# The numbers that one-hots are compared with, moved to PSUM, and forward sums placed anew

**Trace summary.** One profiled execution on the slowest core, in us unless ns is written; L12 is line 12 of the kernel. 1 busy time (PEld: TensorE's weight loads), 2 busy tenths in 40 slices (PEclk: granted clock), 3 DMA queues, 4 the chain that ended last, 5 costly groups with the idle time before them and its releaser, 6 DMA issues.

```text
span 2058.2 us, 28547 instructions
## 1 busy us (share of the span) xinstructions
PE 1943.7 (94%) x8235; PEld 1335.0 (65%) x8235; DVE 1216.6 (59%) x2692; ACT 680.2 (33%) x1470; POOL 997.6 (48%) x967
## 2 busy tenths in 40 slices
PE   7999999999999999999999889999999499999998
PEld 3446544455555555554555566888888488888897
DVE  4999991068888886555787668555558711111111
ACT  2332333333333333333433222222223722222243
POOL 0000001067777777776667777777762024333332
PEclk9999999999999999999999899999997699999999
DMA  8432235466666666666655454333332754544573
GB/s 294 156 143 98 108 153 225 178 191 198 195 197 198 192 192 190 210 200 194 214 159 174 145 159 137 103 101 102 99 90 83 268 164 113 129 112 123 131 197 74
DMA packets 135875, 328.74 MB, mean 160 GB/s; under 512 B 24592, under 2 KB 66864, under 8 KB 134448
## 3 DMA queue, kind: packets, MB, share of 16 engines
q1 hardware_dynamic: 81744, 201.34, 26.9%
q0 software_dynamic: 50688, 123.79, 23.5%
q10 hardware_dynamic: 3296, 1.80, 0.3%
HBM read 198.13 MB, written 128.71 MB: 159 GB/s over the span
## 4 chain that ended last, share of the span: by engine, by line
PE 79%; DVE 7%; DMA 6%; issue 3%; POOL 3%; ACT 1%; DVEq 1%; ACTq 0%; POOLq 0%
PE bank L696 27%; PE bank L789 11%; PE bank L2046 10%; PE bank L2057 9%; PE bank L1975 4%; PE bank L1966 4%; POOL arena L755 3%; PE bank L603 3%; DMA arena<-table_bwd,arena 3%; DMA arena<-table_fwd,arena 2%; DVE arena L854 1%; PE bank L785 1%; PE bank L1876 1%; DVE arena L415 1%; PE bank L786 1%
## 5 line engine op out<-in xcount | busy, mean ns | idle before, releaser
L696 PE MATMUL bank<-arena,work 128*128 128x512 f32 x1600 | 734.8, 596 | 4.2 <-ACT arena L689 1.8
L854 DVE TENSOR_TENSOR arena<-arena,bank 128x257 f32 x880 | 369.7, 420 | 208.1 <-PE bank L789 136.9
L755 POOL DMA_INDIRECT arena<-table_fwd,arena x416 | 424.7, 1021 | 132.9 <-issue 95.7
L755 POOL DMA_INDIRECT arena<-table_bwd,arena x416 | 410.9, 988 | 155.2 <-issue 83.7
L696 PEld LDWEIGHTS bank<-arena,work 128*128 128x128 f32 x1600 | 292.8, 190 | 277.1 <-issue 264.1
L789 PE MATMUL bank<-arena,onehot 128*128 x1344 | 398.0, 392 | 23.6 <-DMA arena<-table_bwd,arena 14.0
L689 ACT ACTIVATE arena<-bank 128x512 f32<-128x512 f32 x400 | 238.1, 595 | 413.8 <-PE bank L696 409.3
L789 PEld LDWEIGHTS bank<-arena,onehot 128*128 128x128 f32 x1344 | 233.7, 192 | 102.1 <-issue 80.2
L1790 ACT ACTIVATE arena<-bank,work 128x256 f32<-128x256 f32 (+1 forms) x280 | 120.6, 431 | 285.5 <-PE bank L2046 278.8
L1582 DVE TENSOR_TENSOR xn<-bank,work 128x256 f32<-128x256 f32 x56 | 23.8, 425 | 321.5 <-PE bank L2057 321.5
L1106 POOL DMA_INDIRECT out<-xn,work x56 | 89.5, 1598 | 249.9 <-DVE xn L199 182.5
(11 more groups left out here) (330 smaller groups left out, 1940.5 us busy)
## 6 DMA issues: line engine op xcount, KB each, us to landing
table_fwd<-arena SPq DMA_DIRECT2D x100, 512.0 KB, 2.6
table_bwd<-arena SPq DMA_DIRECT2D x100, 512.0 KB, 3.2
arena<-in_W SPq DMA_DIRECT2D x35, 1024.0 KB, 5.7
arena<-in_W SPq DMA_DIRECT2D x2, 4096.0 KB, 14.6
arena<-table_fwd,arena POOLq DMA_INDIRECT x416, 3.1
arena<-table_bwd,arena POOLq DMA_INDIRECT x416, 2.8
work<-x_transposed SPq DMA_DIRECT2D x50, 128.0 KB, 3.4
mix_rows<-arena SPq DMA_DIRECT2D x25, 256.0 KB, 2.7
```

What stands on the lines that cost most here:

```text
L696: last = pe.matmul(ps[4 + s % 2][:, :], xT[t % 2][:, k * P:(k + 1) * P], ar(W_off[d] + k * 4096 + c * 512, 512), start=(k == 0), stop=(k = ...
L755: e.indirect_dma_start(msg[m % RING][:, 0:C], None, table[d], bass.IndirectOffsetOnAxis(ap=idx[d][:, j:j + 1], axis=0)).then_inc(s_ga[m % ...
L854: vec.tensor_tensor(to, to, ps[sum_bank(n)][:, 0:W], ALU.add).then_inc(s_ac, 1)
```

**Old kernel.**

| What | us |
|---|---|
| median of 3 runs (lowest, highest) | 2059.49 (2058.22, 2063.22) |
| profiled execution, its own time | 2060.01 |
| span of the profiled execution | 2058.2 |
| TensorE matmuls busy | 1943.7 (94%) |
| GpSimd busy | 997.6 (48%) |
| VectorE busy | 1216.6 (59%) |
| forward gathers issued | 418.9 to 971.2 |
| backward gathers issued | 984.6 to 1537.1 |
| TensorE busy from 982 to 1146 (mixer's first turns) | 150.18 of 164 |
| TensorE busy from 1300 to 1560 (mixer's end, MLP) | 258.36 of 260 |
| one-hot builds | 220 of 0.686 each |

**Reference program.**

```python
def _typed_pass(feat, W, bias, src_idx, dst_idx, etypes, norm_per_edge, n):
    proj = jnp.einsum('ni,rio->rno', feat, W)      # 16 relations
    m = proj[etypes, src_idx] + bias               # one row per edge, 53125 edges
    m = m * norm_per_edge[:, None]
    return segment_sum(m, dst_idx, num_segments=n)
...
m_forward = _typed_pass(feat, Wf, forward_bias, src, dst, etypes, norm_f, n)
m_backward = _typed_pass(feat, Wb, backward_bias, dst, src, etypes, norm_b, n)
```

**Change tried.** The numbers 0 to 127 are copied once into the last 128 columns of the PSUM banks 1, 6 and 7, which the sums use in their first 258 columns. A one-hot build reads them from the bank of the sum that was just added. TensorE, before it writes that bank again, also waits until that build is done. The forward sums between the projections, 416 before, become 400, and they are spread over the slots by a weight of six for each slot in which backward sorting runs, and of five for the others, in place of evenly. The mixer's 25 turns take 6 sums each in place of 8 in the first three and about 5 in the others. Eight of the sixteen moved sums lose their split into two halves, which only the sums between the projections have.

```diff
+        iota_at = {b: ps[b][:, 512 - P:512] for b in NARROW}
-        def onehots(n):
+        def onehots(n, bank):
...
-            vec.tensor_tensor(oh_all[:, b:b + 4, :], iota.unsqueeze(1).broadcast_to(four),
+            vec.tensor_tensor(oh_all[:, b:b + 4, :], iota_at[bank].unsqueeze(1).broadcast_to(four),
...
             if n % 4 == 0:
-                e.wait_ge(s_oh, n // 4 + 1)
+                e.wait_ge(s_oh, max(n // 4 + 1, OHS // 4))
+            k = user[n]
+            if k is not None and k % 4 == 3:
+                e.wait_ge(s_oh, min((k + OHS - 3) // 4 + 1, 2 * TE // 4))
...
-                    onehots(n + OHS - 3)
+                    onehots(n + OHS - 3, sum_bank(n))
-        LEFT = 24
+        LEFT = 40
+        def work_upto(s):
+            return 6 * min(s, SORTED) + 5 * max(0, s - SORTED)
         def forward_upto(s):
-            return min(TE - LEFT, max(0, (s - 4) * (TE - LEFT) // (SLOTS - 6)))
+            return min(TE - LEFT, max(0, (work_upto(s) - work_upto(5)) * (TE - LEFT) // (work_upto(SLOTS - 2) - work_upto(5))))
...
-            return TE - LEFT + 8 * t if t <= 3 else TE + (M1E - TE) * (t - 3) // (NT - 3)
+            return TE - LEFT + (M1E - TE + LEFT) * t // NT
...
+                for b in NARROW:
+                    V.mark(vec.tensor_copy(iota_at[b], iota))
+                V.join()
                 e.wait_ge(s_pj, SLOTS)
                 for n in range(0, OHS, 4):
-                    onehots(n)
+                    onehots(n, NARROW[0])
...
-                    add_sums(e, rows_upto(t), rows_upto(t) + 2)
+                    add_sums(e, rows_upto(t), rows_upto(t) + (2 if t + 1 < NT else 4))
...
-                add_sums(e, rows_upto(NT - 1) + 2, M1E + 3)
+                add_sums(e, rows_upto(NT - 1) + 4, M1E + 3)
```

**After the run.** Change in run time: -0.64%.

The changed kernel takes 2046.37 us (median of 5 runs, 2044.9 to 2050.01), where the kernel before took 2059.49 us: a ratio of 0.9936, with a 95% interval from 0.9917 to 0.9955. That is 13 us, or 0.64%. The profiled execution of the changed kernel took 2044.9 us, its span 2042.9 us.

A forecast was written before the change was run, and what follows sets the result against it. TensorE and GpSimd, issuing 832 gathers back to back, were taken to carry the kernel together from 419 to 1500 us. Regaining 22 us less 6 of costs gives 16, so 2059 becomes 2043 us, range 2024 to 2058.

The forecast's parts named there:

- A one-hot build with both operands in SBUF lengthens the gather beside it: GpSimd's gathers: 1.26 us beside a build with both operands in SBUF, 0.95 beside an addition reading one from PSUM.
- two thirds of the gathers' excess: Gather time over 0.95 us each, about 30 us forward and 16 backward; 30 us put on one-hots, to go with PSUM.
- 22 us of idle time: TensorE regains 12 of 24 idle us in the forward slots and 10 of 31 from 982 to 1300 us.
- Moving sixteen sums shifts work without removing it: Sixteen forward sums moved from the slots into the mixer shift TensorE work; no gain counted for it.
- Two costs of 3 us each: About 3 us waiting for one-hots before bank rewrites, about 3 because the 17th backward gather awaits 40, not 24, forward sums.
- The way to a slower time: New waits hold TensorE in the slots and the larger remainder starves backward gathers some 10 us longer: 2068 us.
- 22 - 6 = 16 us: Whole kernel: 22 us of TensorE idle time regained less 6 us of new costs, so 2059 becomes 2043 us.

**Why the prediction was right.**

The main cause is the place of one operand. With the one-hots' numbers in SBUF again and everything else of the change kept, the kernel took 2058.84 us, a ratio of 0.9996 to the kernel before; with them in PSUM it takes 2046.37 us, 0.9936. The difference, 12.4 us, is the whole of the gain within its interval.

- *A one-hot build with both operands in SBUF lengthens the gather beside it, and with one in PSUM this goes.* This was right. Gathers that overlap a build took 1.047 us on average and take 0.958; with the numbers put back into SBUF they took 1.042. Those beside neither a build nor two other instructions with SBUF operands took 0.964 and 0.965. The Trainium skill, "SBUF — State Buffer", section "Who interferes with whom", states that a VectorE instruction with two SBUF inputs contends with a GpSimd instruction that reads SBUF, and that one with at most one SBUF input, outside the 2-port perf modes (which a tensor_tensor like the build does not have), does not. The trace agrees: the gather reads its row numbers from SBUF, the build kept its length (686 and 684 ns), and the gather was the one to get shorter.
- *The one-hots account for two thirds of the gathers' excess, 30 us of GpSimd's time, half forward and half backward.* The halves were right, the size too large: 22.4 us (11.1 and 11.3). Forward gathers still take 994 ns. Those beside a subtraction for a split sum, with both operands in SBUF, take 1.027 us in the changed kernel, where the other forward ones take 0.962.
- *Of this TensorE regains 22 us of idle time, 12 in the slots (the projections, to 982 us) and 10 behind them (the mixer's turns and later stages, to 1300 us).* This term was mis-sized: the operand is worth 12.4 us, by two kernels that differ in it alone. It also looked at idle time alone, and that is less than half of the gain: between the kernel with the numbers put back and the changed one, TensorE's idle time in the same work falls from 56.5 to 51.2 us, and the rest of the gain is that matmuls follow each other more closely and are a little shorter. With the operand and its waits changed and the old placement kept, the slots ended 6.7 us earlier, but idle time in them fell only from 24.2 to 22.2 us; the last backward gather started 11.2 us earlier. The changed kernel's idle time in the slots did fall by 12.5 us, but that is the placement's doing: with the placement alone it fell by 11.6 us, and the time by only about 2. From the turns to the end of the later stages, idle time did not fall by 10 us but rose by 7 (from 30.7 to 37.6), because work had been moved there and the gathers could not follow.
- *Moving sixteen sums shifts work without removing it.* This was right: the placement alone took 2056.30 us, 0.9990 (0.9981 to 1.0000). The slots ended 20 us earlier and the last backward gather started only 2.5 us earlier.
- *Two costs of 3 us each, from new waits and from the larger remainder.* They were too large, which made up for part of the gain's error. The new waits without the operand came to 2061.10 us, 1.0011 (0.9998 to 1.0023): a cost of 1 to 2 us that is not clear of noise. The remainder's stop of GpSimd is real, 11.74 us where it was 4.68, but the earlier end of the slots also took away 12.38 us of waiting for the backward table; the placement as a whole is a gain of about 2 us, barely clear of noise.
- *The way to a slower time* was new waits holding TensorE while the remainder starves the gathers. Both happened in small: 4.2 us of waits for builds, and 18.8 us of waiting for backward gathers in place of 14.0. With 40 sums left but spread evenly over the slots, and the operand in SBUF, the kernel was in fact slower, 2062.15 us, 1.0019 (1.0010 to 1.0029).

In sum, 12.4 us from the operand and about 2 from the placement, less 1 to 2 for the waits, make 12 to 13 us; 13 were measured. That the forecast's 22 - 6 = 16 us came so close is in part luck: the gain was put some 10 us too high, and 6 us of costs were taken off it, which in the runs came to about nothing.

**What to carry to other kernels.**

Where GpSimd issues DMAs back to back and TensorE is fed by them, the length of one issue is the price, and another engine can set it: look for issues that are longer than the shortest, and see which instruction of VectorE stands beside each. A constant operand that can live in unused columns of a PSUM bank is a cheap way out: here its waits cost 1 to 2 us, if anything, for a gain of 12. A stage that ends earlier is no gain while the next one waits for the same supplier: here 20 us in the slots became 2 at the end. And TensorE's idle time is not all that it can regain: here it was less than half.

**What the runs showed of the hardware.**

That the issue of an indirect gather, which the profile counts as GpSimd's, is lengthened by plain fp32 comparisons of VectorE was visible in the trace before (1.26 us beside a build, 0.95 beside an addition that reads PSUM). Nearly all of it goes with one operand in PSUM: gathers beside a build then take 0.958 us on average. Not every gather beside a build was lengthened before: 151 of 265 took at most 0.96 us, and 114 took up to 1.45; what decides between them no run shows. Reading the 128 numbers, repeated four times, from a PSUM bank in place of SBUF cost VectorE nothing: 684 and 686 ns.
